# Packed convolution, spectrum kept on chip, two y modes per mixing matmul, and a pairwise gather

## The chip, the cores and the metric

The kernel runs on the 8 cores of one Trainium2 chip. Each core takes 2 of the 16 images; the cores exchange nothing. The time is device microseconds of the slowest core. Engines: PE (TensorE; PEld is its weight load), DVE (VectorE), ACT (ScalarE), POOL (GpSimd), SP (SyncE, which here only issues DMAs).

## What is computed

Two layers follow one another on x of shape (16, 64, 256, 256), float32. Cut to what matters:

```
# layer 0: 16 x 16 Fourier modes of both signs of kx, mixed over channels, plus a 1x1 convolution
x_ft = rfft2(x)
top  = einsum('bixy,ioxy->boxy', x_ft[:, :, :16, :16], w1)
bot  = einsum('bixy,ioxy->boxy', x_ft[:, :, -16:, :16], w2)
h = gelu(irfft2(top and bot, the rest zero) + einsum('oi,bixy->boxy', conv_w, x) + conv_b + x)
h = group_norm(h, 32 groups) * gn_w + gn_b
# layer 1: Walsh-Hadamard transform along w and h, quaternion mix of channels, soft threshold, inverse
f = einsum('oc,bchw->bohw', Wq, fwht(fwht(h, -1), -2))
f = sign(f) * max(abs(f) - T, 0)
y = ifwht(ifwht(f, -1), -2) + h
```

## The kernel before, in words

The program has two blocks, each with one hand-written instruction stream per engine and semaphores between them.

**modes()** makes the Fourier modes of both images. SP loads x in 16 groups of 8 channels (L188, four buffers in the lower half of `image`). PE transforms along h (`along_h`, L238), ACT copies the result to `rows` (L307), PE transposes (L254), DVE copies to `cols` (L352), PE transforms along w (L264). ACT copies that to `spec` (L315) and stores it to DRAM (L317); when an image is complete SP loads it back as `raw` (L194), once into each half of the partitions. DVE builds the modes and their sign variants from it (`make_modes`, L378 to L390), ACT negates one of them (L326). The weights come on POOL's queue in four chunks of 8 kx values, real and imaginary parts into different halves of the partitions (L221). For each of 32 x values q, PE multiplies 16 y modes (L290), four of them side by side in column groups of 32; ACT copies the result (L337), SP stores every four q to DRAM (L200). At the end DVE spreads the conv weights over the rows below the spectral part (`copy_conv`, L412).

**images()** treats the two images in turn. `schedule()` gives each piece of PE work one of four PSUM slots and its place. *rows* units (L648) turn mixed modes (`kept`, L559) into weights of the inverse transform along w, for a quarter of the rows at a time. *conv* units (L677) are 32 per image, each of 4 rows in each of two halves f of the image: one matmul contracts 64 channels, 32 zero rows and 32 basis rows of the inverse transform (which lie beside the x rows in the buffer), so conv weights and row weights stand together on 128 partitions. x arrives in 64 loads of 2 rows (L566, eight buffers, three of them in `gathered`, `sign` and `soft`); their basis rows have to be copied in again (L879). ACT applies GELU (L777), DVE gathers statistics (L907). After the *group* unit (L707) ACT normalises (L767), PE mixes channels (L715). Then 32 steps of two channels each: transform along w (*fwd_w*, L730) from rows that ACT gathered (L838), along h (*fwd_h*, L737), sign, abs and threshold on ACT, DVE and POOL (L826, L827, L954, L835, L867, L551), back along h (*inv_h*, L746) and w (*inv_w*, L755, with the DVE sums L990 and L991 before it), and y is stored (L621). The rows and first conv units of image 1 stand among the last steps of image 0; there the conv weights are spread again by DVE and POOL.

A float32 matmul shows in the trace as two pairs of a weight load and a matmul. A matmul whose operands use fewer partitions, or whose result has fewer rows, than 128 occupies only row groups or column groups of the array; below, the part it occupies is called a tile.

## Time and profile before

| | |
|---|---|
| runs | median 1039.44 us (1031.95 to 1107.98) |
| profiled execution, slowest core (5) | span 1060.6 us |
| spans of the cores | 1018.3 to 1060.6 us |
| busy, core 5 | PE 85%, PEld 70%, ACT 62%, DVE 50%, POOL 31% |
| DMA | 190.09 MB, mean 179 GB/s |

The time of the profiled execution is its span from the first to the last instruction, 1060.6 us. PE's busy time includes the length of pipelined matmuls, so it is no measure of the peak. The granted clock is 1.00 at 2.4 GHz and 0.50 at 1.2 GHz.

### The profile page before, as it was taken

What the parts mean: (1) busy time and instruction counts of PE and PEld (TensorE: products, weight loads), DVE (VectorE), ACT (ScalarE), POOL (GpSimd) and SP (SyncE); (2) the same over time, 40 slices, a digit from 0 to 9 for tenths busy, and PEclk for the clock granted to TensorE, in tenths of its full rate; (3) what the DMA queues carried; (4) which work ended last, traced back from release to release, by engine and by line L of the source; (5) the groups of instructions that cost most, each with busy time, mean ns of one, the idle gap of its engine ahead of it and who ended that gap; (6) DMA issues with size and microseconds to landing.
All of it is one profiled execution on the core that took longest, in us unless ns stands there. A gap on an engine that the chain in (4) does not pass through costs nothing.

```text
span 1060.6 us, 18762 instructions; the slowest of 8 cores (1018.3 to 1060.6 us)
## 1 busy us (share of the span) xinstructions
PE 897.5 (85%) x7876; PEld 745.0 (70%) x7876; DVE 530.8 (50%) x712; ACT 659.9 (62%) x697; POOL 324.5 (31%) x210
## 2 busy tenths in 40 slices
PE   2778841458996997999999998897998899999996
PEld 1333311446654996999999986563998799999996
DVE  0211121024544663666677775545464466677775
ACT  0112210124666964888999984564883788999993
POOL 0000101100000000665677776000000456677774
PEclk9989875878998887788999999999787688999999
DMA  7999999948995771244455565997664044455554
GB/s 215 298 273 271 271 197 208 211 100 177 200 204 142 316 253 46 80 140 140 150 161 164 160 180 161 200 201 138 280 257 139 20 139 140 141 160 160 160 160 154
DMA packets 88450, 190.09 MB, mean 179 GB/s; under 512 B 11792, under 2 KB 15408, under 8 KB 86320
## 3 DMA queue, kind: packets, MB, share of 16 engines
q1 hardware_dynamic: 78016, 170.88, 57.2%
q0 software_dynamic: 4224, 16.78, 7.9%
q10 hardware_dynamic: 6128, 1.25, 0.7%
q8 instruction: 63, 1.03, 0.4%
q14 instruction: 19, 0.16, 0.1%
HBM read 120.44 MB, written 68.44 MB: 178 GB/s over the span
## 4 chain that ended last, share of the span: by engine, by line
PE 63%; DMA 7%; DVE 3%; ACT 3%; issue 1%; SPq 0%; DVEq 0%
PE psum L730 13%; PE psum L715 12%; PE psum L755 12%; PE psum L746 11%; PE psum L677 6%; PE psum L737 6%; PE psum L648 3%; DMA gathered<-x 3%; DMA soft<-x 2%; DMA sign<-x 1%; ACT image L767 1%; ACT along_w L831 1%; DMA xin<-x 1%; ACT gathered L838 1%; DVE st L920 0%
## 5 line engine op out<-in xcount | busy, mean ns | idle before, releaser
L867 POOL TENSOR_TENSOR soft<-soft,sign 128x1024 f32<-128x1024 f32 x64 | 137.4, 2146 | 527.9 <-ACT soft L835 527.9
L551 POOL TENSOR_TENSOR freq<-soft 128x512 f32<-128x512 f32 x128 | 160.4, 1274 | 5.0
L755 PE MATMUL psum<-wht_full,along_h 128*128 128x128 f32 x1024 | 139.5, 294 | 10.2 <-DVE along_h L991 10.1
L715 PE MATMUL psum<-mix,image 128*128 128x128 f32 x1024 | 139.7, 311 | 5.4 <-ACT image L767 5.1
L730 PEld LDWEIGHTS psum<-wht_full,gathered 128*128 128x128 f32 x992 | 130.3, 209 | 18.7 <-issue 16.6
L715 PEld LDWEIGHTS psum<-mix,image 128*128 128x128 f32 x1024 | 139.1, 226 | 5.7 <-issue 5.2
L755 PEld LDWEIGHTS psum<-wht_full,along_h 128*128 128x128 f32 x1024 | 132.8, 206 | 11.6 <-issue 11.6
L730 PE MATMUL psum<-wht_full,gathered 128*128 128x128 f32 x992 | 136.6, 296 | 0.8 <-ACT gathered L838 0.7
L746 PE MATMUL psum<-wht_full,freq 128*128 128x128 f32 x1024 | 132.9, 286 | 0.0
L746 PEld LDWEIGHTS psum<-wht_full,freq 128*128 128x128 f32 x1024 | 127.1, 202 | 0.5 <-issue 0.4
L838 ACT ACTIVATE gathered<-image 128x1024 f32<-128x1024 f32 x62 | 126.3, 2037 | 0.0
L907 DVE BATCH_NORM_STATS2 resid<-image 128x6 f32<-128x512 f32 x128 | 82.0, 685 | 80.3 <-ACT image L777 75.8
L777 ACT ACTIVATE image<-psum,channel_cols 128x1024 f32<-128x1024 f32 (+1 forms) x66 | 71.7, 1089 | 79.9 <-PE psum L677 79.9
L954 DVE TENSOR_TENSOR soft<-psum,thr 128x1024 f32<-128x1024 f32 x64 | 78.4, 1225 | 60.1 <-ACT psum L827 60.1
L238 PE MATMUL psum<-image,fwd_h 128*64 128x512 f32 x256 | 71.3, 705 | 42.7 <-DMA image<-x 42.7
L677 PE MATMUL psum<-xin,image 128*64 128x256 f32 x640 | 84.7, 396 | 9.1 <-DMA xin<-x 6.0
L737 PE MATMUL psum<-along_w,wht 128*128 128x512 f32 x256 | 80.0, 438 | 10.5 <-DVE along_w L964 10.5
L990 DVE TENSOR_TENSOR along_h<-first_t,psum 128x512 f32<-128x512 f32 x64 | 44.0, 688 | 86.2 <-ACT first_t L856 86.2
L964 DVE TENSOR_TENSOR along_w<-psum,along_w 128x1024 fp32r<-128x1024 f32 x64 | 78.0, 1218 | 14.8 <-ACT along_w L831 14.6
L979 DVE SCALAR_TENSOR_TENSOR resid<-psum,resid 128x1024 f32<-128x1024 f32 x63 | 76.7, 1218 | 8.4 <-PE psum L755 6.6
L307 ACT ACTIVATE rows<-psum 128x512 f32<-128x512 f32 x32 | 19.1, 597 | 96.6 <-PE psum L238 96.6
L238 PEld LDWEIGHTS psum<-image,fwd_h 128*64 128x64 f32 x256 | 22.4, 158 | 80.3 <-issue 51.6
(75 smaller groups left out, 1062.9 us busy)
## 6 DMA issues: line engine op xcount, KB each, us to landing
image<-x SPq DMA_DIRECT2D x16, 2048.0 KB, 27.5
resid<-normed SPq DMA_DIRECT2D x126, 256.0 KB, 3.8
y<-resid SPq DMA_DIRECT2D x63, 512.0 KB, 2.9
normed<-image SPq DMA_DIRECT2D x12, 2048.0 KB, 6.8
xin<-x SPq DMA_DIRECT2D x80, 256.0 KB, 7.8
image<-w_re POOLq DMA_DIRECT2D x4, 2048.0 KB, 20.2
image<-w_im POOLq DMA_DIRECT2D x4, 2048.0 KB, 21.3
gathered<-x SPq DMA_DIRECT2D x16, 256.0 KB, 8.5
```

The lines of the kernel that those rows point to most:

```text
L238: mm = pe.matmul(psum[NPP * j:NPP * j + NPP, 2 * n + u, :], fwd_h[:, s, :], xin[:, g % BUFS, c0:c0 + 2, W * s:W * s + W], start=(s == 0), ...
L551: engine.tensor_tensor(freq[:, i % 2, s], part[:, :, 0], part[:, :, 1], op).then_inc(freq_made, 1)
L677: mm = pe.matmul(psum[C * f:C * f + C, 2 * slot + r // 2, W * (r % 2):W * (r % 2) + W], upper[:, at:at + C], x_bufs[j % X_BUFS][:, f, row, :],
L715: mm = pe.matmul(psum[:, bank + q // 4, P * (q % 4):P * (q % 4) + P], image[:, at:at + P], k["mix"][:, :], start=True, stop=True)
L730: mm = pe.matmul(psum[:, bank + o, at:at + P], rows_of, k["wht_full"][:, :], start=True, stop=True)
L737: mm = pe.matmul(psum[:, bank + o, :], k["wht"][:, :], along_w[:, part, 512 * o:512 * o + 512], start=(part == 0), stop=(part == 1))
L746: mm = pe.matmul(psum[:, bank + o, H * t + P * s:H * t + P * s + P], freq[:, i % 2, s, o, P * t:P * t + P], k["wht_full"][:, :], start=Tru ...
L755: mm = pe.matmul(psum[:, bank + o, W * r + P * s:W * r + P * s + P], along_h[:, s, o, r::2], k["wht_full"][:, :], start=True, stop=True)
L838: act.activation(gathered.rearrange("p o m r -> p m o r"), mixed[:, :, 2 * step + 2:2 * step + 4, :], ACT.Copy).then_inc(step_gathered, 1)
L867: pool.tensor_tensor(part, part, sign[:, i % 2, :], ALU.mult).then_inc(soft_made, 1)
L907: op = dve.bn_stats(parts[:, 2 * i + q, :], image[:, at:at + 512])
L954: dve.tensor_tensor(put, over, k["thr"][:, :].unsqueeze(1).broadcast_to([P, 2, 2 * W]), ALU.subtract).then_inc(copied[SLOT_OF["fwd_h"]], 1)
```

## The change

What it does, part by part:

- The host lays x out twice (`x_modes`, `x_conv`) and the mode weights once (`mode_w`), so that every load is one contiguous run per partition on 128 partitions. The weights come in eight chunks of 4 kx values on ACT's queue, no longer on POOL's.
- The transform along w is done once per image, with `cols` as the weights and the basis as the moving operand, for both halves of the partitions; the result stays on chip (`copy_spectrum` writes `raw`), and the store, the reload and `spec` are gone.
- A mixing matmul covers two y modes: 12 result rows by 128 columns, of which SP stores the matching blocks, in twice as many stores.
- All rows units of an image come before its convolution, on four column groups. x and the spectral part are multiplied by separate matmuls that accumulate in PSUM: x on two row groups of 64 partitions, the spectrum on four of 32, two units at a time. The copies of conv weights and basis rows are gone; x comes in 32 loads of 4 rows.
- The gather writes the two channels of a step side by side, and fwd_w reads every second column.

```diff
-        n = k % quarter - CONV_AHEAD
-        if k < ROW_UNITS - quarter and 0 <= n < SPEC_UNITS:
-            unit("rows", SPEC_UNITS * (k // quarter + 1) + n, (CONV_AHEAD + len(units)) % SLOTS)
+        unit("conv", k, k % SLOTS)
...
+    K_BANKS = ((0, 16, 6), (16, 32, 7), (32, 33, 4))
...
-                    sp.dma_start(raw[C * half:C * half + C, b].rearrange("p r y k -> p (r y k)"),
-                                 spectrum_dram[b].rearrange("c m k -> c (m k)")).then_inc(raw_in[b], 16)
...
+                    for y in range(YP):
+                        first = NY * j + y
...
+                        sp.dma_start(to.rearrange("q h k m -> k q h m"), got[:, :, :, y]
+                                     ).then_inc(mode_stored[n % len(mixed)], 16)
+            for n in range(X_EARLY):
+                sp.dma_start(t["xin"][:, n].rearrange("p f q -> p (f q)"), a["x_conv"][0, n]).then_inc(t["x_in"][n], 16)
...
+            def along_w(b):
+                pe.wait_ge(t_copied, 2 * per_image * (b + 1))
+                if b >= 1:
+                    pe.wait_ge(w_copied, len(K_BANKS) * b)
+                for k0, k1, bank in K_BANKS:
+                    for k in range(k0, k1):
+                        for s in range(2):
+                            for half in range(2):
+                                mm = pe.matmul(psum[C * half:C * half + C, bank, NY * (k - k0):NY * (k - k0) + NY],
+                                               cols[:, s, k, :], fwd_w[:, s, :], start=(s == 0), stop=(s == 1))
+                    mm.then_inc(w_done, 1)
...
+                for pair in range(YS // YP):
+                    for j in range(TILES):
+                        y = YS * j + YP * pair
+                        mm = pe.matmul(psum[NY * j:NY * j + ROWS_OUT, q % SLOTS, YP * C * pair:YP * C * pair + YP * C],
+                                       kept_modes[:, q, y // YP].rearrange("p r y -> p (r y)"),
+                                       wts[k][:, xi, y:y + YP, :].rearrange("p y o -> p (y o)"),
+                                       start=True, stop=True)
...
+            def load_weights(k):
+                if k >= chunks - BUFS:
+                    act.wait_ge(h_done, 2 * (groups - chunks + k + 1))
+                act.dma_start(wts[k].rearrange("p q y o -> p (q y o)"), a["mode_w"][k]).then_inc(w_in[k], 16)
...
+                    if g + 1 == groups - 2:
+                        for k in range(chunks - 1):
+                            load_weights(k)
+                    elif g + 1 == groups - 1:
+                        load_weights(chunks - 1)
+                if (g + 1) % per_image == 0:
+                    copy_spectrum(g // per_image)
...
+                    for q in range(BANKS):
+                        for h in range(2):
...
+                            put = psum[NY * q:NY * q + NY, 2 * slot + h, :].rearrange("p (n o) -> p n o", o=ROWS_O)
...
+            def convolve(b, i):
+                slots = [count(b, "conv", i + n)[0] for n in range(PAIR)]
+                for n in range(PAIR):
...
+                    for g in range(2):
+                        half = slice(C * g, C * g + C)
+                        for f in range(2):
+                            pe.matmul(psum[C * f:C * f + C, 2 * slots[n] + g, :], k["conv"][half, :],
+                                      x_bufs[(i + n) % X_BUFS][half, f, :], start=True, stop=False)
...
+                for row in range(2):
+                    for q in range(BANKS):
+                        group = slice(NY * q, NY * q + NY)
+                        for f in range(2):
+                            mm = pe.matmul(psum[C * f:C * f + C, 2 * slots[q // 2] + q % 2, W * row:W * row + W],
+                                           spec_rows[group, 4 * (i // PAIR) + 2 * row + f, :],
+                                           k["inv_w"][group, :], start=False, stop=row == 1)
...
-                            act.activation(gathered.rearrange("p o m r -> p m o r"),
-                                           mixed[:, :, 2 * step + 2:2 * step + 4, :], ACT.Copy
-                                           ).then_inc(step_gathered, 1)
+                            pairs = mixed[:, :, 2 * step + 2:2 * step + 4, :].rearrange("p m o r -> p m r o")
+                            act.activation(gathered[:, :, :, :], pairs, ACT.Copy).then_inc(step_gathered, 1)
```

The order on PE changes at two places on which the prediction rests. The first is from the end of modes() to the first conv units of image 0. Names: `cols` and `fwd_w` the transform along w, `kept_modes` the modes that are mixed, `inv_h` and `kept` the rows units, `xin` x rows, `conv` the conv weights; in `image` lie the weights. Before:

```order
L238 MATMUL psum<-image,fwd_h 64x512 x8
L264 MATMUL psum<-cols,fwd_w 32x264 x2
L254 MATMUL psum<-identity,rows 128x128 x8
L264 MATMUL psum<-cols,fwd_w 32x264 x2
L290 MATMUL psum<-image,kept_modes 6x64 x512
L123 UNCONDITIONAL_BRANCH
L635 UNCONDITIONAL_BRANCH
L648 MATMUL psum<-inv_h,kept 32x2x32 x64
L677 MATMUL psum<-xin,image 64x256 x20
```

Now:

```order
L212 MATMUL psum<-image,fwd_h 64x512 x8
L231 MATMUL psum<-identity,rows 128x128 x8
L243 MATMUL psum<-fwd_w,cols 64x32 x132
L268 MATMUL psum<-image,kept_modes 12x128 x256
L122 UNCONDITIONAL_BRANCH
L604 UNCONDITIONAL_BRANCH
L617 MATMUL psum<-inv_h,kept 32x64 x256
L632 MATMUL psum<-xin,conv 64x512 x8
L642 MATMUL psum<-inv_w,image 64x256 x16
```

The transform along w has moved behind the last transposes as one run of 132, mixing has half as many matmuls, all 256 matmuls of the rows units stand together, and 24 matmuls now make two conv units (16 before).

The second place is the joint between the images, in the last steps of image 0 (`along_h` marks inv_w, `freq` inv_h, `along_w` the last fwd_h). Before:

```order
L737 MATMUL psum<-along_w,wht 128x512 x4
L648 MATMUL psum<-inv_h,kept 32x2x32 x16
L755 MATMUL psum<-wht_full,along_h 128x128 x8
L648 MATMUL psum<-inv_h,kept 32x2x32 x32
L746 MATMUL psum<-wht_full,freq 128x128 x8
L648 MATMUL psum<-inv_h,kept 32x2x32 x16
L755 MATMUL psum<-wht_full,along_h 128x128 x8
L677 MATMUL psum<-xin,image 64x256 x8
L746 MATMUL psum<-wht_full,freq 128x128 x8
L677 MATMUL psum<-xin,image 64x256 x8
L755 MATMUL psum<-wht_full,along_h 128x128 x8
```

Now:

```order
L703 MATMUL psum<-along_w,wht 128x512 x4
L617 MATMUL psum<-inv_h,kept 32x64 x64
L721 MATMUL psum<-wht_full,along_h 128x128 x8
L617 MATMUL psum<-inv_h,kept 32x64 x128
L712 MATMUL psum<-wht_full,freq 128x128 x8
L617 MATMUL psum<-inv_h,kept 32x64 x64
L721 MATMUL psum<-wht_full,along_h 128x128 x8
L712 MATMUL psum<-wht_full,freq 128x128 x8
L632 MATMUL psum<-xin,conv 64x512 x8
L642 MATMUL psum<-inv_w,image 64x256 x16
L721 MATMUL psum<-wht_full,along_h 128x128 x8
```

Each rows unit is four times as long, and the first two conv units stand together behind the last inv_h.

On ACT the weight loads stand among the copies of the last x groups (`rows` is the copy behind along_h, `raw` the spectrum):

```order
L286 ACTIVATE rows<-psum 128x512 x12
L292 DMA image<-mode_w 128x4096 x7
L286 ACTIVATE rows<-psum 128x512 x2
L292 DMA image<-mode_w 128x4096
L297 ACTIVATE raw<-psum 128x512 x2
L297 ACTIVATE raw<-psum 128x32
```

Before, these loads were POOL's, and ACT had a copy and a store of the spectrum after each group.

## Rows read from the trace of the kernel before

**Rows 1.** Cores: span, mean granted clock.

```profile
core 5: 1060.6 us, clock 0.884
core 6: 1018.3 us, clock 0.943
```

**Rows 2.** Stretches: length; busy PE, PEld, DVE, ACT, POOL; clock, DMA share, GB/s.

```profile
20.00:120.00 100.00, 79.72 (x356) 32.45 (x352) 15.84 (x60) 20.10 (x38) 0.00 (x0) 0.93 0.98 280
...
149.00:181.00 32.00, 0.00 (x0) 0.00 (x0) 5.86 (x17) 0.97 (x2) 4.86 (x3) 0.51 1.02 203
...
252.00:329.00 77.00, 72.91 (x880) 45.55 (x878) 39.24 (x62) 46.77 (x43) 0.00 (x0) 1.00 1.00 192
...
426.00:505.00 79.00, 78.39 (x545) 76.05 (x545) 51.17 (x52) 69.32 (x64) 49.17 (x33) 0.81 0.39 122
507.00:620.00 113.00, 112.99 (x891) 105.03 (x890) 81.09 (x85) 107.07 (x103) 78.87 (x52) 1.00 0.51 159
```

**Rows 3.** Timeline, modes(): start, length, engine; in brackets idle time and releaser.

```profile
17.33 6.51 PE L238 MATMUL psum<-image,fwd_h 128*64 128x512 f32 x16 [17.33 <-DMA image<-x]
...
138.38 5.38 PE L238 MATMUL psum<-image,fwd_h 128*64 128x512 f32 x16 [3.14 <-DMA image<-x]
...
176.29 0.17 DVE L378 TENSOR_SCALAR kept_modes<-raw 64x16 f32<-64x16 f32 x1 [25.71 <-DMA raw<-spectrum]
...
181.34 0.94 PE L290 MATMUL psum<-image,kept_modes 128*6 128x64 f32 x26 [33.89 <-ACT kept_modes L326]
```

**Rows 4.** Timeline, end of mixing to the first conv units.

```profile
219.85 11.39 PE L290 MATMUL psum<-image,kept_modes 128*6 128x64 f32 x387 [5.72 <-issue]
...
227.78 5.51 SPq L200 DMA_DIRECT2D mixed_modes<-raw  x8
...
231.28 0.38 ACT L337 ACTIVATE raw<-psum 128x256 f32<-128x256 f32 x1 [0.87 <-PE psum L290]
...
240.22 5.92 PE L648 MATMUL psum<-inv_h,kept 64*32 64x64 f32 x123 [8.97 <-DMA kept<-mixed_modes]
...
248.78 6.01 PE L677 MATMUL psum<-xin,image 128*64 128x256 f32 x40 [1.53 <-DVE image L574]
```

**Rows 5.** Chain that ended last: the statistics after each convolution.

```profile
331.49 1.90 DVE st L920
...
739.04 1.90 DVE st L920
```

**Rows 6.** Timeline, paces of PE: forward stage, then conv and rows units.

```profile
26.72 3.70 PE L238 MATMUL psum<-image,fwd_h 128*64 128x512 f32 x16 [1.53 <-DMA image<-x]
...
30.36 1.08 PE L264 MATMUL psum<-cols,fwd_w 128*32 128x264 f32 x4
...
296.44 0.99 PEld L648 LDWEIGHTS psum<-inv_h,kept 64*32 64x32 f32 x32 [0.38 <-issue]
...
297.50 0.63 PEld L677 LDWEIGHTS psum<-sign,image 128*64 128x64 f32 x8
...
300.44 1.95 PE L677 MATMUL psum<-xin,image 128*64 128x256 f32 x16
```

**Rows 7.** Groups by form: count, busy us, mean ns of one, idle before.

```profile
L838 ACT ACTIVATE gathered<-image 128x1024 f32<-128x1024 f32 x62 | 126.3, 2037 | 0.0
...
L835 ACT ACTIVATE soft<-soft 128x1024 f32<-128x1024 f32 x64 | 67.7, 1057 | 17.2 <-DVE soft L954 15.9
...
L264 PE MATMUL psum<-cols,fwd_w 128*32 128x264 f32 x64 | 17.2, 392 | 0.6 <-DVE cols L352 0.6
```

**Rows 8.** Timeline, one step at full clock.

```profile
562.92 2.06 ACT L838 ACTIVATE gathered<-image 128x1024 f32<-128x1024 f32 x1
...
565.13 2.02 PE L730 MATMUL psum<-wht_full,gathered 128*128 128x128 f32 x16
```

**Rows 9.** Timeline, joint between the images.

```profile
653.51 2.90 PE L755 MATMUL psum<-wht_full,along_h 128*128 128x128 f32 x16 [3.71 <-DVE along_h L991]
...
656.34 1.87 PE L677 MATMUL psum<-xin,image 128*64 128x256 f32 x8
```

More of the change, by code:

```diff
@@ L173, in modes @@
             half = slice(C * f, C * f + C)
+            loads.append((t["conv"][half, :], a["conv_w_t"]))
             for g in range(2):
@@ L643, in modes_to_rows @@
                 for o in range(ROWS_O):
-                    for h in range(2):
-                        half = slice(HALF * h, HALF * h + HALF)
-                        put = psum[P - NY:, 2 * slot + h, :].rearrange("p (r f o) -> p f r o", f=2, o=ROWS_O)
-                        rows_h = k["inv_h"][half, :].rearrange("p (f s r) -> p s f r", f=2, s=QUARTERS)
-                        mm = pe.matmul(put[:, :, :, o],
-                                       kept[half, :, :, :, ROWS_O * u + o].rearrange("p j r a -> p (j r a)"),
-                                       rows_h[:, quarter], start=True, stop=True)
@@ new lines, in modes_to_rows @@
+                    for q in range(BANKS):
+                        for h in range(2):
+                            half = slice(HALF * h, HALF * h + HALF)
+                            put = psum[NY * q:NY * q + NY, 2 * slot + h, :].rearrange("p (n o) -> p n o", o=ROWS_O)
+                            rows_q = k["inv_h"][half, :].rearrange("p (f u q e) -> p q u e f", f=2, q=BANKS, e=2)
+                            mm = pe.matmul(put[:, :, o],
+                                           kept[half, :, :, :, ROWS_O * i + o].rearrange("p j r a -> p (j r a)"),
+                                           rows_q[:, q], start=True, stop=True)
@@ new lines, in modes_to_rows @@
+                mm.then_inc(full[slot], 1)
+            def convolve(b, i):
+                slots = [count(b, "conv", i + n)[0] for n in range(PAIR)]
+                for n in range(PAIR):
+                    pe.wait_ge(*slot_free(b, "conv", i + n))
+                    pe.wait_ge(x_in[(i + n) % X_BUFS], 16 * (b * (ROW_UNITS // X_BUFS) + (i + n) // X_BUFS + 1))
+                    for g in range(2):
+                        half = slice(C * g, C * g + C)
+                        for f in range(2):
+                            pe.matmul(psum[C * f:C * f + C, 2 * slots[n] + g, :], k["conv"][half, :],
+                                      x_bufs[(i + n) % X_BUFS][half, f, :], start=True, stop=False)
+                if i == 0:
+                    for u in range(SPEC_UNITS):
+                        pe.wait_ge(*in_sbuf(b, "rows", u))
+                for row in range(2):
[5 more added lines that the diff above has]
+                                           k["inv_w"][group, :], start=False, stop=row == 1)
+                        if row == 1 and q % 2 == 1:
+                            mm.then_inc(full[slots[q // 2]], 1)
@@ L980, in _ @@
                                                  ALU.mult, ALU.add).then_inc(copied[slot], 1)
-                    if b + 1 < batch and step == STEPS + 1:
-                        dve.wait_ge(freq_made, 2 * (b + 1) * STEPS)
-                        for n in range(SHARED):
-                            copy_basis(n)
                     if 2 <= step <= STEPS + 1:
@@ L1006, in build @@
         t = {
+            "x_in": [ctx.enter_context(nc.semaphore(f"x_in{n}")) for n in range(X_BUFS)],
             "image": sb("image", [P, HL * W]),
@@ L1018, in build @@
         }
-        modes(nc, psum, a, t, spectrum, mixed_modes, batch)
-        images(nc, psum, a["x"], mixed_modes, normed, out, t, batch)
+        modes(nc, psum, a, t, mixed_modes, batch)
+        images(nc, psum, a["x_conv"], mixed_modes, normed, out, t, batch)
 def constants():
```

298 lines of the change are left out of this document (108 added, 190 removed).

## The prediction

> **What bounds the kernel now.** I first read the cores, because the time is that of the slowest. The profiled execution ends on core 5 after 1060.6 us, while core 6 needs 1018.3 us for the same work at a higher mean clock [rows 1]. Then I read the busy time by stretch, and there are three kinds of stretch [rows 2]. In the forward stage (20 to 120 us) the DMA engines are busy 0.98 of the time at 280 GB/s and PE waits for x. In the convolution (252 to 329 us) they are busy all the time too, but bring only 192 GB/s; these loads fill 64 partitions, the forward ones 128. In the steps PE and ACT are nearly full: at full clock (507 to 620 us) PE is busy 113 us of 113 and ACT 107. So the reader is to see two DMA-bound stages and one that PE and ACT share.
>
> Third, the timeline at the joints. The last x group lands at 138.38 us, but mixing starts 43 us later, at 181.34: the spectrum goes out to DRAM and back, and DVE's make_modes starts when it has returned, at 176.29 [rows 3]. Mixing then ends late, because the weights come at 203 GB/s [rows 2]: the last three eighths of its matmuls run from 219.85 on. The stores, the reload of kept and the first row units end at 248.78, where the convolution begins [rows 4]. It ends with the statistics at 331.49 for image 0 and at 739.04 for image 1 [rows 5].
>
> **Loads of x and weights.** The x groups stay 16 loads of 2.1 MB, now one contiguous run per partition instead of eight. The rate is bounded below by today's 280 GB/s, and above by the convolution's loads: 192 into half the partitions, so 384 into all of them [rows 2]. I take 330, the middle. A group is then 6.35 us. PE needs 3.7 us for along_h of a group [rows 6] and by estimate 1.3 more for the transposes, 5.0, so DMA still sets the pace. The first group landed at 17.33 us [rows 3]; I take 15 and so the sixteenth at 15 + 15 x 6.35 = 110, against 138.4. The weights, eight contiguous loads of 2.1 MB on ACT's queue, follow at once: 16.8 MB / 330 GB/s = 51 us, until 161. On ACT seven of these issues now stand ahead of the last group's copies, and PE's transposes wait for those copies; at the 0.69 us of a store's issue [rows 4] that is 4.8 us, covered by the 6.35 us for which the last group is still on its way.
>
> The Trainium skill ("HBM Reference", Specifications (TRN2)) gives each core some 358 GB/s when both cores of a pair read; by that a group takes 5.9 us, and the sum below is some 11 us better. No row shows a load at that rate.
>
> **Spectrum on chip.** The 43 us from the last x to mixing contain the round trip. Added: along_w once for each image, 132 matmuls, that is 264 pairs of a weight load and a matmul. Small pairs are issued every 29 to 31 ns, whether their weights are 6 columns wide (387 in 11.39 us) [rows 4] or 32 (32 in 0.99 us) [rows 6]. Here they are 64 wide: 29 ns again, or 62 if width counts from here on; 8 to 16 us, I take 12. For image 0 that lies beside the next loads (four buffers, 25 us); without that cover it would cost 12 us. For image 1 it is exposed: 3.7 (along_h) + 2.5 (copies and transposes, an estimate) + 12 + 1 (copying the spectrum, an estimate) + 5 (make_modes and the negation, 176.29 to 181.34 [rows 3]) = 24 us after the last x, at 134. The weights end 27 us after that. So when the round trip is gone, the weights are what is late next.
>
> **Mixing and stores.** 256 matmuls instead of 512, twice as wide. Their 512 pairs at 29 ns are 15 us, below the 51 us of the weights. After the last chunk four x remain, about 3 us, so mixing ends at 164. Today the tail from the last copy at 231.28 to the first row matmul at 240.22 is 8.9 us [rows 4]. It grows by four stores of 0.69 us, and five early x loads now stand between the stores and the end of the block, 1.5 us: 13 us. The row units start at 177 instead of 240.2: **-63 us**.
>
> **Row units ahead of the convolution.** All 256 matmuls (512 pairs) of an image now stand before its convolution; today a quarter does. At 31 ns that is 15.9 us, plus a copy of 1.2 us, against 8.6 us today (240.2 to 248.8): **+8**. Bounds: 1 us less at 29 ns, 9 more at today's 48 ns right after the wait (123 in 5.92 us) [rows 4]. The convolution starts at 194.
>
> **The packed convolution.** Does packing pay? With one column group, matmuls of 264 columns repeat every (1.08 - 0.39) / 3 = 0.23 us, 0.39 being the length of one; 16 pairs of 256 columns in two column groups took 1.95 us, 0.11 each beyond the first [rows 6, 7]. So two column groups run side by side. The row units use two row groups and one column group and reach 31 ns for 64 columns, where one after the other would be 56 [rows 6]. Both halves of the packing are thus seen, though never together. For two units (a couple) there are 16 pairs of 512 columns over four tiles, 16 x 0.45 / 4 = 1.8 us, and 32 pairs of 256 columns over eight, 1.0 us at 31 ns or 2.0 if width counts. Where row units cut in, PE's weight loads stand still for 0.38 us before them and not after them [rows 6]; I add that once. 3.2 to 4.2 us; I take 3.4, since width has not counted so far. DMA needs 1.05 MB / 330 GB/s = 3.2 us for a couple, with four couples loaded ahead, so the two are nearly level. 16 x 3.4 = 54 us, until 248.5, against 80.6 (248.8 to 329.4): **-26**. Image 1: its 15 remaining couples take 51 us against 80.7 (656.34 to 737): **-30** [rows 5, 9].
>
> The Trainium skill ("TensorEngine Tiling (Array Packing)", Key Properties) says that a change of tiling drains TensorE. Our 0.38 us agrees for one direction; by the rule the other would pay too, and the sum is 12 us worse.
>
> **Joint between the images.** Four row units of 128 pairs, 4.0 us instead of 1.1: +11.5. Gone are the basis copies on DVE, behind which inv_w waits 3.71 us [rows 9], and by estimate 2 us of waits for slots: **+6**. POOL's copies of the conv weights go too; they lie beside PE's work and gain nothing.
>
> **Pairwise gather.** The gather takes 2037 ns, Relu on as many elements 1057 [rows 7]. The gather reads steps of 1 KB; reading two neighbours halves their number: 1.06 to 2.04 us, I take 1.1. At full clock the gather ends at 564.98 and L730 starts at 565.13 [rows 8]: ACT sets the step of 6.6 us (52 pairs, 891 in 113 us [rows 2]). A shorter gather leaves PE as the bound; it is busy all the time already, so I give 0.25 us a step (0 to 0.5), and nothing where the clock is 0.81 and a step takes 7.5 us on PE. About 40 of core 5's 64 steps are at full clock: **-10**.
>
> **Sum.** -63 + 8 - 26 - 30 + 6 - 10 = -115 us. Against the profiled 1060.6 that is 946. That execution lies 21 us over the median of the runs, 1039.44, so the median becomes **924**.
>
> **Rivals.** *Loads stay at 280 GB/s*: x ends 17 us later, the weights take 9 more, the convolutions 2 each: 954. For it: the engines are 0.98 busy at that rate. *All at the good bounds* (384 GB/s -20, couples of 3.2 us -6, 0.5 us a step -10, row units -2): 886. *The lower clock spreads*: core 5 runs its steps at 0.81 from 426 to 505 and at full clock from 507; core 6, with a mean of 0.943, has little of it [rows 1, 2]. PE is denser after the change, so it may meet this clock sooner or keep it longer. If all 64 steps take 7.5 us (+36) and the convolutions feel it too (+10): 970. *Both switches drain*: 936. *The other side: the tiles of the packed convolution run one after another.* A couple then costs 16 x 0.45 + 32 x 0.22 = 14.2 us, for 31 couples +335, so 1259; with only two at a time 7.1 us, +115, 1039. At 3.4 + 115 / 31 = 7.1 us a couple the change stops paying. For it: no row has row and column groups at once. Against it: each alone works.
>
> **How the numbers follow.** Forecast 0.50 (its own range 900 to 945), both drains 0.10, slow loads 0.12, lower clock 0.12, good bounds 0.09, failing packing 0.07 (half of it two at a time, half one after another). A measurement of this kernel can tell about 2% from no change. Faster 0.92, same 0.04, slower 0.04. The range 880 to 970 leaves out the failing packing and the outer edges of the others.
>
> **What would show it.** The last x at about 110 us and the weights at about 161; mixing limited by weights, not by make_modes; row units at 31 ns a pair; a couple every 3.4 us with PE and DMA both nearly full; the gather at 1.1 us and steps of 6.3 to 6.4 us at full clock. The prediction is wrong if couples come slower than 4.2 us, if the row units wait for kept beyond 190 us, or if 0.81 covers the steps.

## The result, and the profile after

The changed kernel takes 973.48 us (median of four, 971.5 to 975.41) against 1035.7 (median of four): a ratio of 0.9412, 95% interval 0.9381 to 0.9443. The ratio is that of the fast runs; of the kernel before, one of 1107.98 us is not among them. Its profiled execution has a span of 970.8 us where [rows 1] had 1060.6. It is faster, as forecast, but by 6%: the forecast was 924, and the range ended at 970. By stages of core 5, against the terms of the sum:

| stage (core 5) | before | after | difference | forecast |
|---|---|---|---|---|
| start of the row units | 240.2 | 245.5 | +5 | -63 |
| row units until the convolution | 8.6 | 12.7 | +4 | +8 |
| convolution 0, until its statistics | 82.7 | 53.8 | -29 | -26 |
| last fwd_w of image 0 until the statistics of image 1 | 112.3 | 90.8 | -22 | -24 |
| steps, both images (first to last fwd_w) | 436.9 | 409.5 | -27 | -10 |
| mixing of channels, both images | 140.0 | 120.2 | -20 | 0 |

Four terms hold (the second to fourth lines of the table). The first one is missing whole: 68 us. Steps and mixing give more than forecast, and the rows below show that most of this is not the change but the clock. A clock of 0.81 falls on pairs of cores differently in each execution of one kernel (e11 below shows it), so I compare stages, and cores that had the same clock, wherever a time of a whole execution would mix this in.

Cores of the changed kernel (span, mean granted clock): no core is far from the others now.

```profile
core 5: 970.8 us, clock 0.909
core 6: 968.0 us, clock 0.910
```

The mixing of channels (512 matmuls) in stretches; columns as in [rows 2]. First the kernel before, core 5; then the kernel before, core 6; then the changed kernel, core 6.

```profile
337.00:407.00 70.00, 69.34 (x512) 68.91 (x512) 39.82 (x62) 52.79 (x63) 0.00 (x0) 0.81 0.73 263
```

```profile
330.00:391.00 61.00, 59.96 (x512) 59.60 (x512) 40.14 (x63) 52.02 (x64) 0.00 (x0) 0.95 0.77 297
420.00:600.00 180.00, 179.97 (x1415) 167.14 (x1414) 129.73 (x136) 170.59 (x163) 127.01 (x82) 1.00 0.51 158
```

```profile
315.00:376.00 61.00, 59.95 (x512) 59.59 (x512) 39.58 (x63) 51.99 (x64) 0.00 (x0) 0.96 0.78 299
400.00:580.00 180.00, 180.00 (x1449) 175.49 (x1449) 132.99 (x140) 155.45 (x168) 130.06 (x85) 1.00 0.52 159
```

On core 6, which ran at 0.81 in neither profile, the mixing takes as long after as before, and 180 us of steps hold 1449 matmuls instead of 1415: the step went from 6.61 to 6.46 us, and ACT from 0.95 busy to 0.86. Core 5 had 0.81 in its mixing and in the first steps of both images before, 299 us in all, and not after. Its -47 us in steps and mixing are thus about 12 of the gather (as on core 6, whose steps go from 209.8 and 210.6 to 204.1 in each image) and 35 of a clock that was there in one profile and not in the other. Core 6 alone went from 1018.3 to 968.0, -50.

Now the first stage. PE of the changed kernel, timeline (columns as in [rows 3]):

```profile
14.78 5.64 PE L212 MATMUL psum<-image,fwd_h 128*64 128x512 f32 x16 [14.78 <-DMA image<-x_modes]
...
36.32 5.15 PE L212 MATMUL psum<-image,fwd_h 128*64 128x512 f32 x16 [2.62 <-DMA image<-x_modes]
64.29 1.94 PE L231 MATMUL psum<-identity,rows 128*128 128x128 f32 x8 [22.82 <-DVE cols L342]
...
192.07 5.71 PE L268 MATMUL psum<-image,kept_modes 128*12 128x128 f32 x128 [15.95 <-ACT rows L325]
...
245.54 2.81 PE L617 MATMUL psum<-inv_h,kept 64*32 64x64 f32 x176 [44.03 <-DMA kept<-mixed_modes]
249.62 2.15 PE L617 MATMUL psum<-inv_h,kept 64*32 64x64 f32 x128 [1.28 <-issue]
253.08 2.15 PE L617 MATMUL psum<-inv_h,kept 64*32 64x64 f32 x128 [1.31 <-issue]
```

Three waits stand there that no term of mine had: 22.82 us behind DVE in the forward stage, 15.95 behind ACT in mixing, and 44 behind kept: 39 of these come after ACT's last copy (at 206.3), where I had 13. All row units run at a granted clock of 0.50 (1.2 GHz). Who makes them late: DVE in the kernel before and in the changed one, then SP, and the chain of waits.

```profile
32.91 0.20 DVE L360 TENSOR_TENSOR conv<-conv,identity 64x64 f32<-64x64 f32 x1
```

```profile
62.74 0.45 DVE L351 TENSOR_TENSOR conv<-conv,identity 64x64 f32<-64x64 f32 x2 [33.78 <-DMA channel_cols<-gn_b]
```

```profile
164.96 26.17 SPq L192 DMA_DIRECT2D mixed_modes<-rows  x16
191.18 12.27 SPq L192 DMA_DIRECT2D mixed_modes<-cols  x16
203.49 11.56 SPq L192 DMA_DIRECT2D mixed_modes<-rows  x16
215.10 12.00 SPq L192 DMA_DIRECT2D mixed_modes<-cols  x16
227.14 3.39 SPq L195 DMA_DIRECT2D xin<-x_conv  x5
```

```profile
232.75 12.66 DMA kept<-mixed_modes
```

- DVE's preparation of the constants stands behind the copies of group 1 and waits for the last of ACT's small loads. They land at 61 us; in the kernel before the same instructions ran at 33. Copies and transposes of all later groups queue behind it. x goes on until its four buffers are full at 61 us; from then on PE, at 4.98 us a group, sets the pace and not DMA.
- 64 stores need 62 us on SP, without a gap: the first 16 take 26 us while the weights move (these end at 190), the others 0.75 us each. ACT waits 19.8 us for the first buffer to be stored, and PE for ACT.
- Kept is loaded beside the early loads of x and takes 12.66 us.

Why are small transfers slow beside large ones? The DMA queues from 20 to 36 us (packets, MB, share of 16 engines; q1 is SP's, q10 ACT's):

```profile
q1 hardware_dynamic: 341, 4.85, 93.2%
q10 hardware_dynamic: 340, 0.29, 6.5%
```

One packet of x for each packet of the constants, though one carries 16 KB and the other 1 KB or less. ACT has some 1500 such packets, 94 for each of the 16 engines, and an x packet takes 0.80 us in the mean of 5 to 61 us: 75 us if all of them met one, and 56 passed. The counts of the two queues differ by at most 4 in every 3 us between 6 and 57 us, whatever the packets hold, 4 bytes or 16 KB. The Trainium skill ("DMA: Bandwidth & Descriptors", Queues, rings and completion order) says that each engine goes round robin between the queues that have work, and changes queue after a whole packet of typically some 9 to 17 descriptors. The trace agrees with the turns; a turn is one of the trace's packets here. I had not weighed it: contiguous x makes eight times larger packets (16 KB instead of 2 KB), so a small one behind them waits longer.

The convolution, where the forecast was close: PE's timeline, the stretch on core 5, and the start of the statistics in the chain of waits.

```profile
274.27 1.95 PE L632 MATMUL psum<-xin,conv 64*64 64x512 f32 x16
276.15 1.12 PE L642 MATMUL psum<-inv_w,image 32*64 32x256 f32 x32
277.19 1.09 PE L632 MATMUL psum<-xin,conv 64*64 64x512 f32 x8
```

```profile
258.00:306.00 48.00, 46.96 (x746) 17.16 (x735) 35.83 (x57) 30.27 (x29) 0.00 (x0) 0.97 0.82 264
```

```profile
311.96 1.90 DVE st L875
...
675.53 1.90 DVE st L875
```

A couple takes 1.88 + 1.04 = 2.92 us: 16 pairs on four tiles, then 32 pairs on eight. No idle time stands between the two kinds, but the change has a price, which the starts of the single matmuls show. Inside a block a set of four x matmuls, one for each tile, follows the last set after 0.43 us, and a set of eight spectrum matmuls after 0.216. From x to spectrum it is 0.54, from spectrum to x 0.35, and behind the first set of each block 0.05 is added. That makes 0.16 and 0.19 us for the two changes, 0.35 us in each couple of image 0 that does not wait for x. In the steps, where L721 and L712 both use the whole array, the first matmul of L712 follows the last of L721 after 0.117 us, as matmuls do inside L721. The Trainium skill ("TensorEngine Tiling (Array Packing)", Key Properties) says that a change of the tiling mode drains TensorE. The trace agrees, in both directions; my 0.38 us in one direction was nearly the sum of the two.

### The profile page after: what moved, and what is told of

Read it like the earlier page. It is cut to its first block, busy times and chain, and to the rows that moved or that the text cites. A ratio compares the mean times of both kernels' runs of the same rounds, so it can differ in the third digit from the quotient of the medians.

```text
span 970.8 us, 19536 instructions; the slowest of 8 cores (961.8 to 970.8 us)
## 1 busy us (share of the span) xinstructions
PE 790.3 (81%) x8340; PEld 658.0 (68%) x8340; DVE 503.5 (52%) x690; ACT 577.2 (59%) x695; POOL 298.2 (31%) x196
## 4 chain that ended last, share of the span: by engine, by line
PE 64%; DMA 5%; DVE 3%; ACT 2%; issue 2%; ACTq 0%; SPq 0%; DVEq 0%
PE psum L696 13%; PE psum L721 13%; PE psum L712 12%; PE psum L681 11%; PE psum L703 6%; PE psum L632 4%; PE psum L642 2%; DMA gathered<-x_conv 2%; PE psum L617 2%; DMA kept<-mixed_modes 1%; DMA xin<-x_conv 1%; ACT image L733 1%; DVE along_w L915 1%; ACT along_w L798 1%; DVE resid L862 1%
## 5 line engine op out<-in xcount | busy, mean ns | idle before, releaser
L721 PE MATMUL psum<-wht_full,along_h 128*128 128x128 f32 x1024 | 133.7, 285 | 8.5 <-DVE along_h L937 8.5
L721 PEld LDWEIGHTS psum<-wht_full,along_h 128*128 128x128 f32 x1024 | 127.6, 199 | 9.9 <-issue 9.6
L696 PE MATMUL psum<-wht_full,gathered 128*128 128x128 f32 x992 | 130.1, 286 | 0.0
L712 PE MATMUL psum<-wht_full,freq 128*128 128x128 f32 x1024 | 126.7, 277 | 0.1
L681 PE MATMUL psum<-mix,image 128*128 128x128 f32 x1024 | 119.6, 281 | 5.8 <-ACT image L733 5.1
L681 PEld LDWEIGHTS psum<-mix,image 128*128 128x128 f32 x1024 | 118.9, 198 | 6.3 <-issue 5.2
L712 PEld LDWEIGHTS psum<-wht_full,freq 128*128 128x128 f32 x1024 | 121.0, 194 | 0.5 <-issue 0.4
L930 DVE SCALAR_TENSOR_TENSOR resid<-psum,resid 128x1024 f32<-128x1024 f32 x63 | 76.6, 1216 | 18.4 <-PE psum L721 11.5
L793 ACT ACTIVATE sign<-psum 128x1024 bf16<-128x1024 f32 x64 | 65.5, 1023 | 26.5 <-PE psum L703 26.5
L802 ACT ACTIVATE soft<-soft 128x1024 f32<-128x1024 f32 x64 | 67.6, 1057 | 21.8 <-DVE soft L909 21.8
L733 ACT ACTIVATE image<-image,st 128x1024 f32<-128x1024 f32 (+1 forms) x64 | 77.2, 1226 | 1.4 <-DVE st L889 1.4
L798 ACT ACTIVATE along_w<-psum 128x1024 fp32r<-128x1024 f32 x64 | 65.6, 1024 | 14.1 <-PE psum L696 14.1
```

Of the source, the lines that this page charges most:

```text
L681: mm = pe.matmul(psum[:, bank + q // 4, P * (q % 4):P * (q % 4) + P], image[:, at:at + P], k["mix"][:, :], start=True, stop=True)
L696: mm = pe.matmul(psum[:, bank + o, at:at + P], rows_of, k["wht_full"][:, :], start=True, stop=True)
L712: mm = pe.matmul(psum[:, bank + o, H * t + P * s:H * t + P * s + P], freq[:, i % 2, s, o, P * t:P * t + P], k["wht_full"][:, :], start=Tru ...
L721: mm = pe.matmul(psum[:, bank + o, W * r + P * s:W * r + P * s + P], along_h[:, s, o, r::2], k["wht_full"][:, :], start=True, stop=True)
L733: act.activation(part, part, ACT.Identity, bias=offset, scale=scale).then_inc(normed, 1)
L930: dve.scalar_tensor_tensor(rest, slot_cols(slot)[:, begin:], 1.0 / HW, rest, ALU.mult, ALU.add).then_inc(copied[slot], 1)
```

## The experiments

**e1: the constants.** DVE prepares them after group 12.

```diff
-                if g == 1:
+                if g == 12:
                     make_constants()
```

> The changed kernel, with VectorE's preparation of the constants moved behind the thirteenth group instead of the second; no work is left out. Theory: the second group's copies stand behind that wait, and it ends at 61 us because the small packets of the constants go turn about with the 16 KB packets of x; so PE lost 23 to 28 us there. Then no wait before 110 us, the last along_h starts at 110 to 116 us instead of 135.9, the weights end near 165 instead of 190, the whole chain of stores moves up, and the time falls by 20 to 26 us, to about 950. Rival (the loads themselves are what is slow, so that without the wait PE only waits for x instead): the last along_h starts at 125 us or later, time down by less than 10 us.

PE of e1, core 5:

```profile
114.63 3.70 PE L212 MATMUL psum<-image,fwd_h 128*64 128x512 f32 x16
...
219.23 2.83 PE L617 MATMUL psum<-inv_h,kept 64*32 64x64 f32 x176 [42.58 <-DMA kept<-mixed_modes]
```

The last along_h ends at 118.3 us instead of 139.6 and the row units start at 219.2 instead of 245.5, -26 (-21 in the median of the eight cores). So the wait was the constants', and the loads were not slow: 334 GB/s between 20 and 100 us where I had 330, the last x at 111 where I had 110. The medians of e1 to e3 (991.25, 990.19 and 1008.4) are from another chip, on which the kernel before took 1045.68 and the changed kernel did not run; so of these three I read the stages alone, on core 5 and in the median of the cores, and e5 and e6 give the time.

**e2: the stores.** Eight x modes to a store; the buffers are rows, two in cols, and raw.

```diff
-    STORED = 4
+    STORED = 8
...
-                 for memory in (rows.rearrange("p n q -> p (n q)"), cols.rearrange("p s k c -> p (s k c)"))
-                 for n in range(2)]
+                 for memory, count in ((rows.rearrange("p n q -> p (n q)"), 1), (cols.rearrange("p s k c -> p (s k c)"), 2),
+                                       (raw.rearrange("p b k m -> p (b k m)"), 1))
+                 for n in range(count)]
```

> The changed kernel, with eight instead of four x modes in each store (32 stores instead of 64, as many bytes and packets) and four buffers, so that ScalarE never waits for a buffer; no work is left out. Theory: the stores' issues on SP (0.74 us each, 64 of them) and the buffer that the first of them holds are what ends mixing and the stores late. Then ScalarE's wait of 19.8 us is gone, mixing ends with the weights near 194 us instead of 201.5, the last store is issued near 205 instead of 227, the row units start near 222 to 226 instead of 245.5, and the time falls by about 20 us, to 953. Rival (the 3072 packets of 256 bytes are the limit, whatever number of issues they come in): the last store lands near 225 us as now, time within 5 us of 973. My prediction's own step, that the weights alone set the end of mixing and the stores add a tail of a few us, would give 960 or more here.

SP and PE of e2:

```profile
160.61 20.61 SPq L193 DMA_DIRECT2D mixed_modes<-rows  x8
181.26 12.43 SPq L193 DMA_DIRECT2D mixed_modes<-cols  x16
193.74 5.76 SPq L193 DMA_DIRECT2D mixed_modes<-raw  x8
```

```profile
216.35 2.79 PE L618 MATMUL psum<-inv_h,kept 64*32 64x64 f32 x176 [28.94 <-DMA kept<-mixed_modes]
```

The same packets in half the issues: the last store is issued at 199.5 instead of 227.1, mixing ends at 187.4 instead of 201.5, the row units start at 216.4, -29 (-20 in the median of the cores). The edit also gives each group of eight modes a buffer of its own. But SP had no gap in its stores before it, and an issue still takes 0.72 to 0.78 us with 96 packets as with 48, so it is the number of stores that costs. The first eight still take 20.6 us beside the weights.

**e3: kept ahead of x.** The five early loads of x wait for kept.

```diff
-            for n in range(X_EARLY):
-                sp.dma_start(t["xin"][:, n].rearrange("p f q -> p (f q)"), a["x_conv"][0, n]).then_inc(t["x_in"][n], 16)
...
+            sp.wait_ge(kept_in, KEPT_LOADS * 16)
-            for j in range(X_EARLY, X_BUFS):
+            for j in range(X_BUFS):
                 load_x(sp, 0, j)
```

> The changed kernel, with the five early loads of x for the convolution put behind the loads of kept instead of ahead of them; no work is left out. Theory: kept takes 12.7 us from its issue because its packets go turn about with those of x. Then kept lands 4 to 5 us after its issue, the row units start near 237 us instead of 245.5, x comes beside the row units, and the time falls by 7 to 9 us, to about 965. Rival (x is then late for the convolution and takes back what kept gained): first row unit at 237 but PE waits for x before the convolution, time within 3 us of 973.

The chain and PE of e3:

```profile
226.15 3.87 DMA kept<-mixed_modes
```

```profile
230.16 2.81 PE L616 MATMUL psum<-inv_h,kept 64*32 64x64 f32 x176 [32.70 <-DMA kept<-mixed_modes]
236.93 2.16 PE L616 MATMUL psum<-inv_h,kept 64*32 64x64 f32 x128 [3.96 <-issue]
243.40 2.15 PE L616 MATMUL psum<-inv_h,kept 64*32 64x64 f32 x128 [4.31 <-issue]
```

Kept lands after 3.87 us instead of 12.66, and the row units start 15 us earlier. But they now take 18.4 us instead of 12.7: x moves beside them, and PE waits 4 us instead of 1.3 between blocks of 128 pairs. The theory holds for kept; a part is given back, as in the rival, though not by a wait for x. The convolution starts 10 us earlier.

**e4 and e6: the three together**, and **e5: the changed kernel itself** beside e6 on one chip.

> The three edits together: constants' preparation later, 32 stores of eight modes, kept ahead of x; no work is left out. Theory: the three waits follow one another, so their gains add: last along_h near 112 us, weights until 165, mixing end near 168, row units near 190 instead of 245.5, time down by 50 to 56 us, to 917 to 925. Rival (with mixing begun earlier the stores lie wholly under the weights and are slowed by their 16 KB packets): row units at 205 or later, time 935 to 945.

> The changed kernel itself, on the chip on which the next three run. Theory on the clock: the change did not move the 0.81 clock by itself, it is the chip that grants it; then the kernel's stages up to the convolution take the same 258 us here as in its first profile, but mixing between channels takes 60 us only on cores that keep the full clock and 69 us on those at 0.81, and the time is 973 on a chip without 0.81 and 985 to 1005 on one with it. Rival (the shorter convolution keeps the clock up): no 0.81 here, 970 to 976.

> The three edits together once more (constants' preparation later, 32 stores of eight modes, kept ahead of x), now beside the changed kernel on one chip; no work is left out. In its first run the convolution began at 210.8 us, against 258.2 in the changed kernel. Theory: those 47 us are kept to the end: 45 to 50 us less than the changed kernel on this chip (0.95 of it). Rival (the stages behind it give some back, as x comes later): 35 us or less.

PE of e4, core 5:

```profile
192.94 2.81 PE L617 MATMUL psum<-inv_h,kept 64*32 64x64 f32 x176 [19.16 <-DMA kept<-mixed_modes]
...
210.79 3.69 PE L632 MATMUL psum<-xin,conv 64*64 64x512 f32 x16
```

In e4 the last along_h ends at 120.4, the row units start at 192.9 and the convolution at 210.8 instead of 258.2: most of what the three gain alone adds up, as expected, and the rival (205 or later) is out. Its time, 968.43 us on the chip of e1, can't be set against the 917 to 925 expected, since all its cores had 152 to 241 us at 0.81. e5 took 990.25 us and e6 948.04, -42 or 0.957 of it, between the theory (45 to 50) and the rival (35 or less); against the kernel before of that chip (1041.97) that is 0.9498 (0.9473 to 0.9524) for e5 and 0.9098 (0.9068 to 0.9128) for e6. So the three waits were worth 42 us, and the version with them mended beats both kernels. The convolution of e6 starts 44 us earlier than that of e5 (208.6 and 252.8, medians of the cores), so nearly all of it reaches the end. Core 1 of e5, mixing of channels (columns as in [rows 2]):

```profile
316.00:385.00 69.00, 68.07 (x512) 67.78 (x512) 40.19 (x63) 53.28 (x64) 0.00 (x0) 0.82 0.70 267
```

The same kernel takes 68 us here and 60 in its first profile. The rival in e5, that the change itself keeps the clock up, falls.

**e7 and e8: the gather.** e7 is the changed kernel with the old gather, e8 the kernel before with the new one.

```diff
...
-                            pairs = mixed[:, :, 2 * step + 2:2 * step + 4, :].rearrange("p m o r -> p m r o")
-                            act.activation(gathered[:, :, :, :], pairs, ACT.Copy).then_inc(step_gathered, 1)
+                            act.activation(gathered.rearrange("p o m r -> p m o r"),
+                                           mixed[:, :, 2 * step + 2:2 * step + 4, :], ACT.Copy
+                                           ).then_inc(step_gathered, 1)
```

> The changed kernel with the gather as it was before (row pairs read at steps of 1 KB, gather of 2.04 us instead of 1.12); no work is left out. Theory: a step is bound by PE at 6.47 us with the short gather, and by ScalarE at 6.6 us with the long one, so a step at full clock is 0.1 to 0.15 us longer and the time 6 to 10 us more. Rival (ScalarE has slack either way, the gather lies under PE): 0 to 2 us more. My prediction's term, 0.25 us a step, would give 16 us more.

> The kernel before with nothing but the pairwise gather; no work is left out. Theory: as in the changed kernel, a step at full clock falls from 6.61 to about 6.47 us, 6 to 10 us less in all, 0.99 of the kernel before. Rival (nothing but the gather's own length changes, PE or the 0.81 clock bounds the steps): within 2 us. My prediction's term of 0.25 us a step at full clock would give 10 to 16 us less.

e7 takes 1002.64 us, 12.4 more than e5; 10 of them are in the steps (209.2 and 209.3 us instead of 204.2 and 204.1, medians of the cores), 0.16 us for each of 62 gathers. e8 takes 1031.67, 0.9893 (0.9863 to 0.9923) of the kernel before, -10.3: less than the 2% that counts as faster, but its interval leaves out 1. Set against e8, which has the same gather, e5 gives the rest of the change on one chip: -41. The groups of e7, of e8 and of the changed kernel (count, busy us, mean ns, idle before):

```profile
L805 ACT ACTIVATE gathered<-image 128x1024 f32<-128x1024 f32 x62 | 127.2, 2051 | 0.0
```

```profile
L839 ACT ACTIVATE gathered<-image 128x1024 f32<-128x1024 f32 x62 | 69.5, 1122 | 0.0
```

```profile
L806 ACT ACTIVATE gathered<-image 128x1024 f32<-128x1024 f32 x62 | 69.5, 1121 | 0.0
```

**e9: smaller packets of x.** Four loads with 4 KB in each partition instead of one with 16 KB.

```diff
-                sp.dma_start(xin[:, g % BUFS].rearrange("p c q -> p (c q)"), x_g[g]).then_inc(x_in[g % BUFS], 16)
+                to = xin[:, g % BUFS].rearrange("p c q -> p (c q)")
+                for at in range(0, GROUP * 2 * W, GROUP * W // 2):
+                    part = slice(at, at + GROUP * W // 2)
+                    sp.dma_start(to[:, part], x_g[g][:, part]).then_inc(x_in[g % BUFS], 16)
...
```

> The changed kernel, with each group of x loaded by four transfers with 4 KB in each partition instead of one with 16 KB; no work is left out. Theory: on each DMA ring the small packets of the constants go turn about with the packets of x, about 94 of them to a ring, so their wait is 94 times an x packet: 16 KB packets take 0.6 to 0.8 us and make it 61 us, 4 KB packets take 0.16 to 0.2 us. Then the constants are in at 22 to 30 us instead of 61, PE does not wait there, and the last along_h ends at 112 to 122 us instead of 139. Rival (the constants wait for the bytes queued ahead of them): they are in near 61 us as now.

DVE of e9, core 6:

```profile
30.49 0.43 DVE L354 TENSOR_TENSOR conv<-conv,identity 64x64 f32<-64x64 f32 x2
```

The constants are used at 30.5 us without a wait (on core 4 at 33.2, after a wait of 1.3) instead of at 62.7, by nothing but the size of the packets beside them: turn about, not bytes ahead. The last along_h ends at 125 us and the row units start at 222.9 on core 6, which takes 945.8 us as a whole (968.0 with 16 KB packets, neither with a stretch at 0.81). The one execution took 972.13, on core 4, which had 152 us at 0.81. The end of along_h is 3 us later than the theory's range; the loads moved 282 GB/s between 20 and 40 us, and 331 in the 20 us behind that (core 4).

**e10: the packing's worth.** Each x matmul twice.

```diff
-                            pe.matmul(psum[C * f:C * f + C, 2 * slots[n] + g, :], k["conv"][half, :],
-                                      x_bufs[(i + n) % X_BUFS][half, f, :], start=True, stop=False)
+                            for again in range(2):
+                                pe.matmul(psum[C * f:C * f + C, 2 * slots[n] + g, :], k["conv"][half, :],
+                                          x_bufs[(i + n) % X_BUFS][half, f, :], start=True, stop=again == 0)
```

> The changed kernel, with each matmul of the convolution's x part done twice (the second overwrites the first), so that a couple takes PE about 4.8 us, near the 5.0 of the kernel before, while the loads stay as they are; no work is left out. Theory: the convolution of the changed kernel is bound by PE (2.9 us a couple, DMA 0.8 busy), so it grows by 16 x 1.9 = 30 us in each image and the time by 55 to 60 us: without the packing the contiguous loads would have given little. Rival (DMA bounds it, packing has slack): less than 15 us more in each image.

The time is 1045.1, of one execution, on a chip on which the changed kernel did not run; I read the stage. On core 6 the convolution of image 0 takes PE 77.7 us from its first matmul to its last instead of 49.8, as in the kernel before (78.0), while the loads come as in the changed kernel:

```profile
254.00:329.00 75.00, 75.00 (x988) 30.77 (x984) 36.78 (x60) 31.80 (x30) 0.00 (x0) 0.97 0.49 170
```

PE is busy all the time and DMA half. So with as much work on PE as before, contiguous loads bring next to nothing there; PE bounds it, and the packing is what pays. The kernel before with contiguous loads alone was not run.

**e11 and e12: x in the gap.** e11 is e6 again; e12 issues the five early loads of x on ACT's queue behind the weights, and only the other three wait for kept.

```diff
...
                         load_weights(chunks - 1)
+                        for n in range(X_EARLY):
+                            act.dma_start(t["xin"][:, n].rearrange("p f q -> p (f q)"), a["x_conv"][0, n]).then_inc(t["x_in"][n], 16)
...
```

> The three edits together, as a measure for the next kernel on the same chip: 0.91 of the kernel before, as on the chip before (948 to 1042).

> The three edits, and the five early loads of x for the convolution issued on ScalarE's queue right behind the weights, so that they use the 20 us in which only stores and kept move; no work is left out. Theory: between the weights' end at 172 us and the landing of kept at 195 us the DMA engines move 47 GB/s; x then comes there, the row units take 12 to 13 us instead of 17.7 since nothing stands beside their instructions' fetches, and the convolution starts with five units in place: 5 to 8 us less than the three edits alone. Rival (the stores' small packets go turn about with x and end later): the row units start 3 to 6 us later and nothing is gained.

PE of e11, core 4, and of e12, core 1:

```profile
190.25 2.81 PE L617 MATMUL psum<-inv_h,kept 64*32 64x64 f32 x176 [17.59 <-DMA kept<-mixed_modes]
...
210.95 3.69 PE L632 MATMUL psum<-xin,conv 64*64 64x512 f32 x16
```

```profile
197.96 2.79 PE L619 MATMUL psum<-inv_h,kept 64*32 64x64 f32 x176 [25.43 <-DMA kept<-mixed_modes]
...
212.75 3.57 PE L634 MATMUL psum<-xin,conv 64*64 64x512 f32 x16
```

The rival holds: the last store is issued at 191 instead of 184, the row units start at 198.0 instead of 190.3, take 14.8 us instead of 20.7, and the convolution starts at 212.8 instead of 211.0. The medians of the cores, 195.4 against 189.4 and 210.6 against 209.0, say the same. Nothing is gained; what moves x out of the way of one transfer puts it in the way of another. On this chip the clock of 0.81 came and went: six executions of e11 took 927 to 1006 us, and in the profiled one two cores alone had it (span, mean granted clock):

```profile
core 4: 942.5 us, clock 0.901
core 5: 941.8 us, clock 0.900
core 6: 924.6 us, clock 0.935
core 7: 914.8 us, clock 0.933
```

So their medians, 946.35 and 967.51, compare clocks and not kernels.

## Why the prediction was right and wrong

**Wrong: the first term, "-63": the row units start at 245.5 where I had 177.** Its rates held: loads at 334 GB/s in e1 (330), the weights in 53 us (51), along_w of image 0 in 11 us for 264 pairs (12; image 1 took 14). The 68 us add up on core 5: the weights end 29 late, at 190.3; ACT's last copy comes 16 behind them instead of 3; from it to the row units 39 pass instead of 13. Three steps failed.
- "DMA still sets the pace" and the last x at 110 us: I costed the constants at nothing because their instructions did not change. What changed was the traffic beside them. DVE uses them at 62.7 us, where it did at 33, PE then runs behind x, and the weights, whose loads stand on ACT behind the copies of the late groups, start and end late. e1 gets 26 us back on core 5, 21 in the median of the cores.
- "It grows by four stores of 0.69 us": the price of a store was right, the count was not. I counted the last group's and not the chain of 64 on SP, 48 us at full pace and 62 with the weights beside it, longer than the 51 that I gave the weights. So the stores, not the weights, were late next. e2 gets 29 us back on core 5, 20 in the median.
- "13 us" from the last copy to the row units, with five x loads at 1.5 us of issue: I priced their issues on SP and not their packets beside kept. e3 brings kept in after 3.9 us instead of 12.7.

The three overlap: together 42 us in time (e6 against e5). The sign that I had named, row units that wait for kept beyond 190 us, was there. With the three mended the convolution starts at 211 to 213 on the cores shown, where I had 194; the rest is the last along_h at 120 instead of 114, a tail of 18 us instead of 13, and row units that wait for their instructions.

**Right in the main by its reasons: the packed convolution.** -29 and -22 against -26 and -24 with the joint. Both kinds of packing work at once, width does not count; a couple takes 2.92 us, 0.3 under my lower bound, and PE bounds it (e10). The rival of serial tiles is out. One part of the sum was wrong: inside their blocks both kinds are faster than I had (1.72 and 0.86 us instead of 1.8 and 1.0), and both changes of tiling cost, not one: 0.35 us together. So the rival in which both switches drain had the mechanism, at about half its price.

**Near, but not for my reason: the row units, +4 for +8.** Four column groups run a pair in 17 ns at a granted clock of 0.50, not 31; PE then waits 1.3 us after every 128 pairs, which makes 27, under my bound of 29.

**Right in size, in part by luck: the gather.** -10 forecast, -10.3 in e8, 12.4 in e7, about -12 between the profiles on core 6. ACT's slack rose and PE became the bound, as forecast. But I had 0.25 us in some 40 steps; at full clock a step went from 6.61 to 6.46 us, 0.15, and in e8 and on core 6 none of the 64 steps ran at 0.81.

**Not forecast: the clock.** I had a rival in which 0.81 spreads, and held it still otherwise. In the first profiles it left core 5, which took 35 us off the profiled time, and e5 shows the same kernel with it. So the profiled -90 hides a larger miss. Core 6, without 0.81 in either, shows -50: +6 at the start of the row units, where I had -63, and -56 behind it, where the other terms give -52. And on the chip of e5 the rival is borne out in part. e8, the kernel before with the new gather, has 0.81 for 81 to 96 us on each core, in the mixing alone; e5 has it for 123 to 168 us, in both convolutions too, and the first convolution takes PE 52.8 us where the first profile had 49.0 (medians of the cores). That the denser PE is the reason is not shown.

## What to carry to other kernels

Making one transfer's packets larger taxes every small transfer that runs beside it: list what else is on the queues in that stretch, count its packets per DMA engine, and multiply by the time of a large one: that is the most it can wait (75 us here, and 56 passed). Count the issues of a whole chain on its queue, not only those after the last producer, and set them against the transfer that you call the bound. And before a profile's time is used as the base of a sum, see on a core with full clock how much of it is the clock of that one execution.

## What the runs showed of the hardware

- **Turn about between queues**, one packet each, whatever their size: 341 to 340 above, and 30 instead of 62 us for the constants when the packets beside them are a quarter as large (e9).
- **A change between 64x64 and 32x64 tiles costs** 0.16 and 0.19 us, by direction, in the changed kernel's convolution, though no idle time shows there.
- **PE's instructions come by DMA, and a run of short ones seems to outrun them.** 128 pairs of a weight load and a matmul are 256 instructions and last 2.15 us in the row units; then PE stands still. Each further block starts 1.3 to 1.5 us after an instruction packet of 16 KB has ended: in the changed kernel one runs from 250.70 to 251.63 and another from 254.13 to 255.47 us, and the pairs start at 253.08 and 256.81. The wait is 1.1 to 1.6 us on quiet queues (e2) and 4 to 5.7 us beside loads of x (e3, e11). In e2, at a granted clock of 1.00, 128 pairs last 1.97 us, but the next block still comes 3.45 us after the last, as at 0.50 in the changed kernel. So the 27 ns a pair are not PE's own pace; that the fetch sets them is argued, since no run changed the number of instructions.
- **The granted clock of 0.81** comes by pairs of cores: in e11 cores 4 and 5 had it between 639 and 798 us, their neighbours 6 and 7 never. In e5, on another chip, all eight had it in the convolutions and the mixing, in pieces of 2 to 25 us. What decides it stays open; e10, with a longer and denser convolution, had it on three pairs and not on the fourth.
